# Expert blocks from the oldest row on, waits by table, and another split of the gelu, the second bias and the gate product

## The edit

Blocks of an expert are read from its oldest rows to its newest. The table now holds, for each block, whether one of the three blocks before it may share tokens with it (`clash`), and whether it holds rows of the second half of the graphs (`landed`); the first eight loads wait for the scatters that they need only. The padding blocks use four sets of rows. The attention and expert parts stand in one program block, without a barrier between them; `x1` has two buffers; half of the expert matrices are split into halves during the attention loop. In the expert part ScalarE computes the gelu twice, once as the rounded half to SBUF and once in full back into PSUM; TensorE adds the second bias with a matmul of ones; VectorE multiplies by the gate from PSUM; and TensorE turns the rows of a later block before layer 1. The core of the diff, without regard to indentation:

```diff
-            x1 = sb(ph, "x1", [P, T, D], F32)
+            x1 = sb(ph, "x1", [P, 2, T, D], F32)
...
+                with dve.Fori(1, EARLY_MATS + 1) as i:
+                    graph(2 * i, 1)
+                    expert_lo(i - 1)
...
-                    base(G - 1, 1)
                     scatter(G - 1, 1)
-                    for q in range(2):
-                        pool.wait_ge(scattered[q], rows_of(q, G // 2))
+                base(G - 1, 1)
...
-                        if not early(g, 1):
-                            dve.wait_ge(base_stored, 16 * g)
+                    if not early(g):
+                        dve.wait_ge(base_stored, 16 * (g - 1))
...
+                dve.scalar_tensor_tensor(near[:], back(beyond), 0.0, over_back(not_early[:]), ALU.is_lt, ALU.max)
+                then(dve.tensor_tensor(other[:], back(ended_no), over_back(ended_no[:, now]), ALU.not_equal))
+                then(dve.tensor_tensor(near[:], near[:], other[:], ALU.mult))
+                then(dve.tensor_reduce(block_clash[:], near[:].rearrange("p q h -> p h q"), AX.X, ALU.max))
+                dve.scalar_tensor_tensor(block_clash[:], ended_no[:, now], float(E), block_clash[:],
+                                         ALU.is_lt, ALU.mult).then_inc(experts_found, 1)
...
                     def load_rows(j, s):
+                    if early(j, FIRST_LOADS):
+                        for q in range(2):
+                            due = sp.value_load(landed[0:1, q, bass.ds(j, 1)], min_val=rows_of(q, MIDDLE // 2), max_val=rows_of(q, G // 2))
+                            wait_apart(sp, scattered[q], due)
...
+            def gpsimd_experts(pool):
+                pool.wait_ge(table_ready, 4)
+                pool.wait_ge(base_stored, 16 * G)
...
-                            now = pool.value_load(switch[0:1, bass.ds(j, 1)], min_val=0, max_val=ADDS)
+                        now = pool.value_load(clash[0:1, bass.ds(j, 1)], min_val=0, max_val=ADDS)
...
                     def hidden(j, s):
+                    for half in (True, False):
                         for c in range(C):
-                            i = act.activation(h_sb[:, s % HSLOTS, c, :], bank[2 + s % 2][:, c * BLOCK:(c + 1) * BLOCK], ACT.Gelu,
+                            full = bank[2 + s % 2][:, c * BLOCK:(c + 1) * BLOCK]
+                            i = act.activation(h_hi[:, s % HSLOTS, c, :] if half else full, full, ACT.Gelu,
                                                bias=b1_all[:, bass.ds(e, 1), c:c + 1].rearrange("p o c -> p (o c)"))
...
-                    def weigh(j, s):
-                            i = act.activation(y[:, s, t, :], y[:, s, t, :], ACT.Copy, scale=gate[:, s, t:t + 1])
...
-                    def with_b2(j, s, turn):
-                        dve.tensor_tensor(y[:, s], bank[4 + s % YBANKS][:].rearrange("p (t d) -> p t d", t=TB),
-                                          b2_all[:, bass.ds(e, 1), :].to_broadcast([P, TB, D]), ALU.add).then_inc(ye_ready, 1)
+                def weigh(j, s):            
+                        i = dve.tensor_scalar(y[:, s, t, :], bank[4 + s % YBANKS][:, t * D:(t + 1) * D], gate[:, s, t:t + 1], None,
+                                              ALU.mult)
...
-                    def hidden_hi(j, s):
-                        dve.tensor_copy(both(h_hi[:, s % HSLOTS]), both(h_sb[:, s % HSLOTS])).then_inc(h_hi_done, 1)
...
-                        dve.tensor_tensor(both(h_lo[:, s % HSLOTS]), both(h_sb[:, s % HSLOTS]), both(h_hi[:, s % HSLOTS]).bitcast(F32),
+                    dve.tensor_tensor(both(h_lo[:, s % HSLOTS]), bank[2 + s % 2][:], both(h_hi[:, s % HSLOTS]).bitcast(F32),
                                           ALU.subtract).then_inc(h_lo_done, 1)
...
                     def layer2(j, s):
+                        pe.matmul(bank[4 + s % YBANKS][:, t * D:(t + 1) * D], ones[:],
+                                  b2_rows[:, bass.ds(e, 1), :].rearrange("p o n -> p (o n)"), start=True, stop=False)
...
                     def step(j, s, turn, more=2):
-                        if more >= 1:
-                            layer1(j + 1, s + 1)
                         if more >= 2:
                             turn_rows(j + 2, (s + 2) % SLOTS, turn + (s + 2) // SLOTS)
+                    if more >= 1:
+                        layer1(j + 1, s + 1)
                         layer2(j, s)
```

More of the change, by code:

```diff
@@ new lines, in vector_attention, with weights_lo, lo_of, norm_stats @@
+            def vector_attention(dve):
+                dve.memset(bv_stage, 0.0).then_inc(bias_zeroed, 1)
+                dve.memset(ones[:].bitcast(F32), 1.0)
+                dve.memset(rows[:], 0.0).then_inc(rows_zeroed, 1)
+                def weights_lo(some, done):
+                    for i, n in enumerate(some):
+                        dve.wait_ge(hi_made, done + i + 1)
+                        dve.tensor_tensor(w_lo[n][:].rearrange("p c n -> p (c n)"), w_stage[n],
+                                          w_hi[n][:].bitcast(F32).rearrange("p c n -> p (c n)"), ALU.subtract).then_inc(lo_made, 1)
+                def lo_of(dst, src, hi, relu):
+                    if relu:
+                        return dve.scalar_tensor_tensor(dst, src, 0.0, hi.bitcast(F32), ALU.max, ALU.subtract)
+                    return dve.tensor_tensor(dst, src, hi.bitcast(F32), ALU.subtract)
+                def norm_stats(n, src, g, first=False):
+                    for t in range(T):
+                        i = dve.bn_stats(st[n][:, t, :], src[:, t, :])
+                    i.then_inc(stats_step[n], 1)
+                    wait_apart(dve, stats_step[n], 2 * g + 1)
+                    for t in range(T):
+                        i = dve.bn_aggr(mv[n][:, t, :], st[n][:, t, :])
+                    i.then_inc(stats_step[n], 1)
+                    if not first:
+                        dve.wait_ge(rstd_ready[n], g)
+                    dve.wait_ge(stats_step[n], 2 * g + 2)
+                    dve.tensor_scalar(neg_mean[n][:], mv[n][:, :, 0], -1.0, None, ALU.mult)
+                    dve.tensor_scalar(var_eps[n][:], mv[n][:, :, 1], EPS, None, ALU.add).then_inc(var_ready[n], 1)
+                def stats1(g, first=False):
+                    dve.wait_ge(xnorm_loaded, 16 * g + 16)
+                    norm_stats("1", x_norm, g, first)
+                def stats2(g, q):
+                    dve.wait_ge(x1_ready, 2 * g + 2)
+                    norm_stats("2", x1[:, q], g, early(g, 1))
+                def xnT(g, c):
+                    dve.wait_ge(xnT_hi_ready, 2 * g + c + 1)
+                    lo_of(xnT_lo[:, c, :], bank[2 + c][:], xnT_hi[:, c, :], False).then_inc(xnT_lo_ready, 1)
+                def qk(g, u):
+                    dve.wait_ge(qk_relu, 4 * g + u + 1)
+                    lo_of(qk_lo[:, u, :], bank[4 + u][:], qk_hi[:, u, :], False).then_inc(qk_lo_ready, 1)
+                def route_in(g, c):
+                    dve.wait_ge(xn2T_hi_ready, 2 * g + c + 1)
+                    lo_of(xn2T_lo[:, c, :], bank[2 + c][:], xn2T_hi[:, c, :], False).then_inc(xn2T_lo_ready, 1)
+                def wide(ap):
+                    return ap.to_broadcast([P, T, E])
+                def route_choose(g):
@@ new lines, in places, with places_top @@
+                def places(g):
+                    dve.wait_ge(route_step, ROUTE * g + CHOOSE + 5)
+                    dve.tensor_tensor(carry[:], carry[:], bank[2][:, T * E:(T + 1) * E], ALU.add).then_inc(ranks_read, 1)
+                    for k in range(2):
+                        i = dve.tensor_tensor(place_top[:, k], place[:], is_top[:, k], ALU.mult)
+                    i.then_inc(route_step, 1)
+                def places_top(g):
+                    dve.wait_ge(route_step, ROUTE * g + CHOOSE + 6)
+                    dve.tensor_reduce(slot_f[:], place_top[:], AX.X, ALU.add).then_inc(route_step, 1)
@@ new lines, in vector_attention @@
+                stats1(0, True)
+                weights_lo("qkv", 0)
+                dve.wait_ge(hi_made, 4)
+                dve.tensor_tensor(bias_v[32:33, :], bv_stage[32:33, :], bias_v[32:33, :].bitcast(F32),
+                                  ALU.subtract).then_inc(lo_made, 1)
+                for c in range(C):
+                    xnT(0, c)
+                weights_lo("o", 4)
+                dve.wait_ge(router_psum, 1)
+                router_f = bank[7][:, 0:C * E].rearrange("p (c e) -> p c e", c=C)
@@ new lines, in vector_attention @@
+                for u in range(2 * C):
+                    qk(0, u)
+                stats1(1)
+                dve.wait_ge(consts_made, 1)
+                dve.tensor_scalar(pad_set[:], block_i[:], PAD_SETS - 1, None, ALU.bitwise_and).then_inc(pad_set_made, 1)
+                dve.wait_ge(pad_set_made, 1)
+                dve.tensor_scalar(pad_at[:], pad_set[:], float(BLOCK), float(DUMMY), ALU.mult, ALU.add).then_inc(pad_set_made, 1)
+                dve.wait_ge(pad_set_made, 2)
```

(273 more changed lines are left out.)

1560 lines of the change are left out of this document (656 added, 904 removed).

## What the kernel has to compute

```python
x = x + gnn(layernorm(x), adj)      # relu q, k, v; softmax of masked q k^T; relu(att v Wo + bo)
tokens = layernorm(x)
probs = softmax(tokens @ router_w.T)
rw, re = top_k(probs, 2); rw = rw / rw.sum(-1)
out = tokens
for e in range(8):
    h = gelu(tokens @ w1[e] + b1[e])        # exact gelu
    out = out + combine[:, e:e+1] * (h @ w2[e] + b2[e])
x = x + out
```

## Where the time went without the edit

| what | value |
| --- | --- |
| median of 3 runs | 1626.83 us (1625.89 to 1629.01) |
| profiled execution | 1626.74 us, span 1625.0 us |
| PE busy | 1422.9 us (88%) |
| DVE busy | 1262.3 us (78%) |
| POOL busy | 1028.5 us (63%) |
| ACT busy | 907.1 us (56%) |
| output stores of the attention part | x32, 512 KB each, 2.8 us to landing |

### Its profile

One profiled execution on the slowest core, in us unless ns is written; L12 is line 12 of the kernel. 1 busy time (PEld: TensorE's weight loads), 2 busy tenths in 40 slices (PEclk: granted clock), 3 DMA queues, 4 the chain that ended last, 5 costly groups with the idle time before them and its releaser, 6 DMA issues. The chain is left out here.

```text
span 1625.0 us, 38391 instructions
## 1 busy us (share of the span) xinstructions
PE 1422.9 (88%) x9614; PEld 1254.9 (77%) x9615; DVE 1262.3 (78%) x3716; ACT 907.1 (56%) x1922; POOL 1028.5 (63%) x943
## 2 busy tenths in 40 slices
PE   6999999999999999999999951788888888888880
PEld 5888888888888888888888840788777877887780
DVE  5788898888888988889888865577777777777770
ACT  5655555555655555555555532566666666666650
POOL 3346646556466565664655645377787878787785
PEclk9999999999999999999999985899999999999995
DMA  9233343333423333334333212587677777777764
GB/s 305 98 128 123 119 150 112 119 143 117 145 110 127 141 109 130 132 119 148 112 121 144 93 67 76 127 134 130 121 132 127 129 121 133 128 128 125 127 84 48
DMA packets 144925, 202.48 MB, mean 125 GB/s; under 512 B 13220, under 2 KB 102200, under 8 KB 144760
## 3 DMA queue, kind: packets, MB, share of 16 engines
q0 software_dynamic: 52096, 74.11, 24.3%
q1 hardware_dynamic: 92608, 127.80, 24.1%
q10 hardware_dynamic: 184, 0.15, 0.1%
HBM read 111.15 MB, written 90.85 MB: 124 GB/s over the span
## 5 line engine op out<-in xcount | busy, mean ns | idle before, releaser
L1170 POOL DMA_INDIRECT out_rows<-y,token x270 | 463.8, 1718 | 141.3 <-issue 69.8
L392 POOL DMA_INDIRECT rows_dram<-rows,slot x256 | 258.5, 1010 | 346.3 <-DVE slot L691 279.7
L1322 PE MATMUL bank<-xT_hi,now 128*128 128x256 f32 x540 | 164.1, 304 | 92.4 <-DVE xT_lo L1276 92.4
L1208 ACT ACTIVATE h_sb<-bank,b_all 128x256 f32<-128x256 f32 x270 | 113.2, 471 | 210.8 <-PE bank L1324 210.8
L580 DVE TENSOR_TENSOR w_hi<-bank,w_hi 128x512 fp32r<-128x512 f32 x256 | 172.1, 683 | 54.4 <-ACT bank L474 54.3
L1322 PEld LDWEIGHTS bank<-xT_hi,now 128*128 128x128 f32 x540 | 102.4, 190 | 116.4 <-issue 113.3
L1322 PE MATMUL bank<-w_hi,h_hi 128*128 x540 | 162.2, 300 | 1.3 <-issue 1.3
L1324 PE MATMUL bank<-xT_hi,now 128*128 128x256 f32 x540 | 152.8, 283 | 0.0
L1323 PE MATMUL bank<-xT_lo,now 128*128 128x256 f32 x540 | 152.5, 282 | 0.0
L1323 PE MATMUL bank<-w_lo,h_hi 128*128 x540 | 150.9, 279 | 0.0
L1324 PE MATMUL bank<-w_hi,h_lo 128*128 x540 | 150.7, 279 | 0.0
(11 more groups left out here) (192 smaller groups left out, 4632.3 us busy)
## 6 DMA issues: line engine op xcount, KB each, us to landing
xrow<-rows_dram SPq DMA_DIRECT2D x135, 272.0 KB, 2.8
adj_t<-in_adj SPq DMA_DIRECT2D x32, 1024.0 KB, 5.0
x_norm<-in_x SPq DMA_DIRECT2D x32, 512.0 KB, 3.2
x_res<-in_x SPq DMA_DIRECT2D x32, 512.0 KB, 3.5
out_rows<-x SPq DMA_DIRECT2D x32, 512.0 KB, 2.8
out_rows<-y,token POOLq DMA_INDIRECT x270
w_lo<-in_L_ffn_w SPq DMA_DIRECT2D x16, 256.0 KB, 6.0
rows_dram<-rows,slot POOLq DMA_INDIRECT x256, 2.4
```

The lines of the kernel that those rows point to most:

```text
L392: pool.indirect_dma_start(rows_dram, bass.IndirectOffsetOnAxis(ap=slot[:, q, k, t:t + 1], axis=0), rows[:, q, t, :], None).then_inc(scatte ...
L1170: pool.indirect_dma_start(out, bass.IndirectOffsetOnAxis(ap=token[:, s, t:t + 1], axis=0), y[:, s, t, :], None, compute_op=ALU.add).then_i ...
L1208: i = act.activation(h_sb[:, s % HSLOTS, c, :], bank[2 + s % 2][:, c * BLOCK:(c + 1) * BLOCK], ACT.Gelu, bias=b1_all[:, bass.ds(e, 1), c:c ...
L1322: pe.matmul(dst, a_hi, b_hi, start=start, stop=False)
```

## Forecast, written ahead of the run

GpSimd's indirect adds were taken to bound the kernel: first add at 1010, plus 270 x 1.96, plus 3, plus 6.6 for the last landing, gave 1549 us. The prediction was 1548 us, between 1522 and 1578.

## Measured

New time over old: 0.9456, so faster.

The kernel takes 1538.95 us after the change, the median of 4 runs (1538.08 to 1539.31), against 1627.23 us before it in the same comparison: a ratio of 0.9456 (95% interval 0.944 to 0.9472). The profiled execution took 1539.31 us, its span 1537.6 us.

The account below looks back on a forecast made before the run.

Parts of the forecast that it names:

- GpSimd sets the end: Behind the routing, 270 indirect adds on GpSimd set the end: 545 of 583 us back to back, about 38 us waits.
- TensorE is second, at 3.50 us a block against 4.04 us: In the expert part TensorE, by its busy time for 28 matmuls a block, comes behind GpSimd's two adds a block.
- the moves between the engines that were called off the path: In the expert part, work moved between ScalarE, VectorE and TensorE was claimed to be off the path that sets the time.
- TensorE with two more matmuls stays under two adds: Two more matmuls of 0.12 us make TensorE 3.74 us a block, under 3.92 us for two GpSimd adds.
- 35 us of waits gone: Between GpSimd's adds, oldest rows first and four sets of padding rows remove 35 of 38 us of waits.
- The first add near 1010 us: At the start of the expert part, GpSimd's first add was to come near 1010 us, 26 us sooner.
- The wait of 7.07 us before the last residual: At the end of the attention part, the doubled x1 was to remove this wait of 7.07 us.
- the attention loop, of which little was to be lost: Before the expert part, the forecast took little time to be lost in the attention loop; no size given.
- A mean add of 1.66 us, from one cast less: VectorE loses one of two SBUF casts a block, so GpSimd's mean add falls from 1.718 to 1.66 us, 16 us in all.

## Review

### Why the time was forecast well and the reason for it only in part

The main cause: before the change two paths had the same pace of about 4.1 us a block, GpSimd's two long adds and the loop of TensorE, ScalarE and VectorE, in which TensorE stood 0.68 us a block before layer 1 because the rows for it were turned only behind the layer 1 ahead. That loop finished a block every 4.14 us, 555 of the 581 us between the first and the last add. The change shortened both, and GpSimd now runs at 3.73 us. With the turn put back behind layer 1 and nothing else, the changed kernel took 1597.21 us, so 58.3 of the 88.3 us went again, though the adds stayed at 1.56 us. With the gelu kept in PSUM, so that its adds took 1.58 us instead of 1.72, and the order of work as it was, the kernel before took 1619.2 us, 7 us less; its loop was slower by some 5 us, so short adds alone give 12 us by estimate. Next to this, putting back the waits of GpSimd at changes of expert and padding blocks cost the changed kernel 34.8 us. The two prices overlap: together they make 93.1 us, more than the whole gain. The kernel before with the turn put first and nothing else was not run.

- **GpSimd sets the end.** True after the change: waits at the changes put back cost 34.8 us, and 270 matmuls left out gave 2.4 us. Before the change it was only half true: the adds kept the loop's pace, and what GpSimd added to it were its waits, after which it stayed behind, by 25.2 us at the last block.
- **TensorE is second, at 3.50 us a block against 4.04 us.** This step failed. The forecast took TensorE's busy time for its pace and left out 92.4 us of waiting before layer 1. With it the loop took 4.10 us where adds were short and GpSimd waited, and 4.14 us over all blocks. The order of the turn, which the forecast did not price, was what let the shorter adds count; the moves between the engines that were called off the path include the one that mattered most. That TensorE with two more matmuls stays under two adds, 3.74 us by forecast, came out: 3.62 us busy.
- **35 us of waits gone.** Came out: the gaps between adds lost 34.8 us. Of these 30.2 stood in gaps over 1 us, nearly all at changes and padding blocks; the other 4.6 were mostly GpSimd waiting for rows of the slow loop, which the forecast did not see.
- **The first add near 1010 us.** Mis-sized: 1024.58, 14.6 us later. The wait of 7.07 us before the last residual did go. But the attention loop, of which little was to be lost, ended 11.0 us later, and the last scatter ended 2.2 us earlier than before instead of 7, at 1003.7. The eight matrices split in the loop account for 5.6 us of its delay, since with all splits behind it the loop ended that much earlier; the first add then came only 0.8 us earlier, as the splits delay what follows instead. The larger part is the last store of the base sum: ready at 1006.0, it was issued at 1015.41, 9.4 us later, behind eight row loads that SyncE issues 2.4 us apart, and had landed when the seed of the add counters started at 1020.21. That the store would gain by going first was not tried.
- **A mean add of 1.66 us, from one cast less.** Mis-sized: 1.564 us, 25.9 us less over 270 adds, and the reason was beside the point. Before the change, 33.5 us of added length stood in 85 adds that began during VectorE's subtraction of two SBUF operands for the low half of the hidden rows. The casts had 8.3 us, of which the cast that left had only 1.1 and the cast of weights that stayed 7.1. A PSUM operand takes the collision with the subtraction away, but the place of the subtraction does most of it as well: with both operands in SBUF again, 54 adds met it, 34 of them only at its end, and the kernel took 2.9 us more. Why it falls elsewhere now was not tried; a likely reason is that VectorE waits for earlier adds to land just before it (129.0 us in that run), so that its place follows the adds.

Two misses of 14.6 and 25.9 us pulled opposite ways, and the forecast of 1548 us came within 9 us of the measured time. That closeness is in part luck, as is that the shorter adds counted in full: the forecast gave no price to the order of the turn, which let them count.

### What to carry to other kernels

Before a path is called second, add its waits to its busy time: an engine that is 3.5 us busy and stands 0.7 us for its own loop has a pace of some 4.2 us by the sum (4.14 as measured here), not 3.5. Look for a stretch in which the supposed bottleneck waits, and read the other path's pace there; and look whether the work lies ready long before the supposed bottleneck takes it. Where two paths run level, as here, one shortened alone gave little (7 us), and the price of a part had to be found by undoing it in the changed kernel.

### What the runs showed of the hardware

An indirect DMA of GpSimd that is issued while VectorE subtracts two SBUF operands is longer by the rest of that instruction less about 0.12 us. From the timeline before:

```profile
1213.13 0.67 DVE L1287 TENSOR_TENSOR h_lo<-h_sb,h_hi 128x512 fp32r<-128x512 f32 x1
1213.18 2.06 POOL L1170 DMA_INDIRECT out_rows<-y,token  x1 [0.30 <-ACT y L1216]
```

The subtraction ends 0.62 us into the add, and the add takes 2.06 us instead of 1.56. With one operand in PSUM, 60 adds began in the same subtraction at 1.55 to 1.56 us. The Trainium skill, SBUF — State Buffer, section Who interferes with whom, says that a VectorE instruction with two SBUF inputs contends with a GpSimd instruction that reads SBUF, and that one with at most one SBUF input, outside the two-port modes, does not. These traces agree with the first, and with the second where the operand beside SBUF was in PSUM. VectorE's cast of the weights, with its one input in SBUF, did lengthen adds: before the change 62 began in it and 50 of them took 0.14 us more each; in which mode it ran, no run shows.

The collision also went the other way. VectorE's cast of the high half took 0.43 us alone, and in 60 of the 135 blocks before the change 0.57 to 0.80 us, ending 1.29 to 1.39 us into an add that had begun before it; those blocks of the loop took 4.26 us, the others 4.12.

SyncE issued the first eight row loads 1.1 us apart before the change and 2.4 us apart after it, where each reads two more words of a table and waits on them.
